# Weighted row sums moved to TensorE, one tile ahead, and the expert plan read for four tiles at once

## The edit

In the chain the weights of the sums are split into three bfloat16 parts whose sum is the float32 weight. ScalarE multiplies the identity by each of them (24 scaled identities of 128x128 per tile), and TensorE forms the sums as 24 matmuls of 512 columns, one tile ahead; ScalarE copies the result to the bfloat16 total. VectorE's 8 operations are gone. The gate's product changes too: ScalarE no longer copies `u` out of PSUM, GpSimd multiplies the silu by the row scale (one operation per block instead of two), and VectorE forms the product with `u` from PSUM, which holds a PSUM pair until then. All four engines have a new order within a step; gate and up are split into blocks 0, 1 and blocks 2, 3. In `tiles_stage` TensorE reads the plan once for four tiles (layers 0 and 1). In layer 1 SyncE does so too, there are eight weight slots in place of four, and the gate-up and down weights of a tile are loaded together.

```diff
-    def read(self, eng, n):
-        row = self.plan[0:1, bass.ds(n, 1), :].rearrange("a n f -> a (n f)")
+    def __init__(self, nc, plan, r):
+        self.nc, self.total, self.count = nc, r.total, r.homes
+        self.loads, self.places = plan
+
+    def read(self, eng, plan, n, count):
+        rows = plan[0:1, bass.ds(n, count), :].rearrange("a n f -> a (n f)")
         return self.nc.values_load_multi_w_load_instructions(
-            row, engines=[eng.engine], min_val=0, max_val=self.total - 1,
+            rows, engines=[eng.engine], min_val=0, max_val=self.total - 1,
             skip_runtime_bounds_check_because="the routing stage writes every field of the row within its bound")[1]
 
     def within(self, value, top):
         return self.nc.s_assert_within(value, 0, top, skip_runtime_bounds_check_because="the routing stage keeps it within")
 
+    def loads_of(self, eng, n, count):
+        v = self.read(eng, self.loads, n, count)
+        bounded = lambda k: (self.within(v[3 * k + EXPERT], self.total - 1), self.within(v[3 * k + LOAD_HOME], self.count - 1),
+                             self.within(v[3 * k + FRESH], 1))
+        return [bounded(k) for k in range(count)]
+
     def load_of(self, eng, n):
-        fields = self.read(eng, n)
-        return self.within(fields[EXPERT], self.total - 1), self.within(fields[HOME], RING - 1), self.within(fields[FRESH], 1)
+        return self.loads_of(eng, n, 1)[0]
 
     def homes(self, eng, n):
-        fields = self.read(eng, n)
-        return self.within(fields[HOME], RING - 1), self.within(fields[OLD_HOME], RING - 1)
+        v = self.read(eng, self.places, n, RING)
+        return [(self.within(v[2 * k + HOME], self.count - 1), self.within(v[2 * k + OLD_HOME], self.count - 1)) for k in range(RING)]
...
             def middle(i):
-                after(pool, t_round, LINKS * i)
                 for b in range(NB):
-                    n = NB * i + b
-                    pool.wait_ge(u_scaled, n + 1)
-                    pool.tensor_tensor(u[:, b, :], u[:, b, :], row_scale[:, F8_INNER + b * NC:F8_INNER + (b + 1) * NC], ALU.mult)\
-                        .then_inc(u_whole, 1)
-                    pool.wait_ge(u_whole, n + 1)
-                    pool.wait_ge(sil_done, n + 1)
-                    pool.tensor_tensor(t[:, b * NC:(b + 1) * NC], sil[:, b, :], u[:, b, :], ALU.mult).then_inc(t_done, 1)
+                    pool.wait_ge(sil_done, NB * i + b + 1)
+                    pool.tensor_tensor(sil[:, b, :], sil[:, b, :], row_scale[:, F8_INNER + b * NC:F8_INNER + (b + 1) * NC], ALU.mult)\
+                        .then_inc(sil_scaled, 1)
...
+            def combine(i):
+                pe.wait_ge(got_in[i % 3], 16 * K * (i // 3 + 1))
+                pe.wait_ge(idents_done, PARTS * K * (i + 1))
+                after(pe, row_kept, i - 2)
+                after(pe, h_kept, i)
+                for k in range(K):
+                    for part_of in range(PARTS):
+                        last = pe.matmul(ps_tok[:, :], scaled_ident[i % 2][:, part_of, k, :], got[i % 3][:, k, :],
+                                         start=k == 0 and part_of == 0, stop=k == K - 1 and part_of == PARTS - 1)
+                last.then_inc(combined, 1)
...
-            def gate_up(i):
+            def gate_up(i, b):
                 pe.wait_ge(qh_kept, i + 1)
-                for b in range(NB):
-                    after(pe, g_scaled, NB * i + b - 1)
-                    after(pe, u_scaled, NB * i + b - 1)
-                    for half, ps in enumerate((ps_g, ps_u)):
-                        for kt in range(CT):
-                            last = pe.matmul(ps[b % 2][:, 0:NC], qhT[i % 2][:, kt, :],
-                                             qwT[:, kt, half * F8_INNER + b * NC:half * F8_INNER + (b + 1) * NC],
-                                             start=kt == 0, stop=kt == CT - 1)
-                    last.then_inc(gu_done, 1)
+                after(pe, t_done, NB * i + b - 1)
+                if b == 2:
+                    after(pe, route_step, PLACED * (i - 1) + KEPT)
+                for half, ps in enumerate((ps_g, ps_u)):
+                    for kt in range(CT):
+                        last = pe.matmul(ps[b % 2][:, 0:NC], qhT[i % 2][:, kt, :],
+                                         qwT[:, kt, half * F8_INNER + b * NC:half * F8_INNER + (b + 1) * NC],
+                                         start=kt == 0, stop=kt == CT - 1)
+                last.then_inc(gu_done, 1)
...
+            combine(0)
             for step in range(TT + 2):
+                if real(step):
+                    turn_total(step)
                 if real(step - 1):
-                    gate_up(step - 1)
+                    gate_up(step - 1, 0)
+                    gate_up(step - 1, 1)
                 if real(step - 2):
                     logits(step - 2)
                     turn_rows(step - 2)
+                if real(step - 1):
+                    gate_up(step - 1, 2)
+                    gate_up(step - 1, 3)
                 if real(step):
-                    turn_total(step)
+                    turn_h(step)
                 if real(step - 2):
                     places(step - 2)
+                if real(step + 1):
+                    combine(step + 1)
                 if real(step - 1):
                     turn_t(step - 1, 0)
-                if real(step):
-                    turn_h(step)
-                if real(step - 1):
                     turn_t(step - 1, 1)
...
-            def gate(i):
-                for b in range(NB):
-                    act.wait_ge(gu_done, NB * i + b + 1)
-                    after(act, t_done, NB * i)
-                    act.activation(u[:, b, :], ps_u[b % 2][:, :], ACT.Copy, scale=hscale[i % 2][:, :]).then_inc(u_scaled, 1)
-                    act.wait_ge(g_scaled, NB * i + b + 1)
-                    act.activation(sil[:, b, :], g[:, b, :], ACT.Silu).then_inc(sil_done, 1)
+            def scale_idents(i):
+                after(act, combined, i - 1)
+                for k in range(K):
+                    for part_of in range(PARTS):
+                        act.activation(scaled_ident[i % 2][:, part_of, k, :], ident_bf[:, :], ACT.Copy,
+                                       scale=part[:, part_of, i * K + k:i * K + k + 1]).then_inc(idents_done, 1)
+
+            def keep_total(i):
+                act.wait_ge(combined, i + 1)
+                after(act, total_turned, i - 1)
+                act.activation(total[i % 2][:, :], ps_tok[:, :], ACT.Copy).then_inc(total_kept, 1)
+
+            def gate(i, b):
+                act.wait_ge(g_scaled, NB * i + b + 1)
+                after(act, t_done, NB * (i - 1) + b + 1)
+                act.activation(sil[:, b, :], g[:, b, :], ACT.Silu).then_inc(sil_done, 1)
...
+            act.wait_ge(parts, 8)
+            scale_idents(0)
+            scale_idents(1)
+            keep_total(0)
             for step in range(TT + 2):
-                if real(step - 1):
-                    gate(step - 1)
-                if real(step - 2):
-                    keep_rows(step - 2)
-                    exponents(step - 2)
                 if real(step):
                     sigmoid_in(step)
                 if real(step - 1):
-                    spread(step - 1, t_round, t, spread_t, tinv20, t_spread)
-                    keep_qt(step - 1, 0)
+                    gate(step - 1, 0)
+                    gate(step - 1, 1)
+                if real(step - 2):
+                    keep_rows(step - 2)
+                if real(step - 1):
+                    gate(step - 1, 2)
+                    gate(step - 1, 3)
                 if real(step):
                     keep_h(step)
+                if real(step - 2):
+                    exponents(step - 2)
                 if real(step - 1):
+                    spread(step - 1, t_round, t, spread_t, tinv20, t_spread)
+                if real(step + 1):
+                    keep_total(step + 1)
+                if real(step + 2):
+                    scale_idents(step + 2)
+                if real(step - 1):
+                    keep_qt(step - 1, 0)
                     keep_qt(step - 1, 1)
...
-            def combine(i):
-                got_i, w = got[i % 3], weight_of[:, i, :]
-                dve.wait_ge(got_in[i % 3], 16 * K * (i // 3 + 1))
-                after(dve, total_turned, i - 1)
-                link = linked(combined, K * i)
-                link(1, dve.tensor_scalar(acc[:, :], got_i[:, 0, :], w[:, 0:1], None, ALU.mult))
-                for k in range(1, K):
-                    dst = total[i % 2] if k == K - 1 else acc
-                    link(k + 1, dve.scalar_tensor_tensor(dst[:, :], got_i[:, k, :], w[:, k:k + 1], acc[:, :], ALU.mult, ALU.add))
...
-            def scale_g(i):
-                for b in range(NB):
-                    dve.wait_ge(gu_done, NB * i + b + 1)
-                    after(dve, t_done, NB * i)
```

(134 more changed lines are left out.)

## What the kernel has to compute

```python
# layer 1
layer_w0 = jax.lax.ragged_dot(sorted_inputs, gate_k, group_sizes, preferred_element_type=jnp.bfloat16)
layer_w1 = jax.lax.ragged_dot(sorted_inputs, up_k, group_sizes, preferred_element_type=jnp.bfloat16)
intermediate = jax.nn.silu(layer_w0) * layer_w1
expert_out = jax.lax.ragged_dot(intermediate, down_k, group_sizes, preferred_element_type=jnp.bfloat16)
unsorted = jnp.take(expert_out, jnp.argsort(sorted_sel), axis=0).reshape(-1, TOP_K, H).astype(jnp.float32)
out = jnp.einsum('tke,tk->te', unsorted, routing_weights.astype(jnp.float32)).astype(jnp.bfloat16)
# layer 2, x = x + out, then the mix
qx, sx, sc = _reorder_quantize_x(xf, up_reorder_index)
g = _qlinear(qx, sx, sc, w_gate, up_reorder_index, out_idx=down_reorder_index)
u = _qlinear(qx, sx, sc, w_up, up_reorder_index, out_idx=down_reorder_index)
t = jax.nn.silu(g) * u
qt, st, sct = _reorder_quantize_x(t, down_reorder_index)
y = _qlinear(qt, st, sct, w_down, down_reorder_index)
```

## The kernel as it stood

| | |
|---|---|
| median of three runs | 3673.23 us (3668.06 to 3680.43) |
| the profiled execution | 3665.83 us, span 3664.3 us, mean granted clock 0.836 |
| PE, PEld busy | 1972.2 us (54%), 1059.3 us (29%) |
| DVE, ACT, POOL busy | 2367.4 us (65%), 1063.4 us (29%), 1797.4 us (49%) |

### Its profile

The page is one execution under the profiler, slowest core; times in us unless marked ns, Lnnn a source line. Parts: engine busy times, 40 slices in busy tenths (PEclk is TensorE's granted clock), DMA queues, the critical chain, the costliest instruction groups (busy, mean ns, idle before and its releaser), DMA issues. The chain is left out here.

```text
span 3664.3 us, 45318 instructions
## 1 busy us (share of the span) xinstructions
PE 1972.2 (54%) x8343; PEld 1059.3 (29%) x8360; DVE 2367.4 (65%) x3312; ACT 1063.4 (29%) x1935; POOL 1797.4 (49%) x1938
## 2 busy tenths in 40 slices
PE   0000004159999999951411077777635444439997
PEld 0000002135555555531201033333313222323332
DVE  5686885138888888856575367777767777731211
ACT  0001000024444444410111056666524443421111
POOL 0003551555555555547057356555567777532332
PEclk9999998579999999985655589999956666669998
DMA  8976778444344343226723265455273222119996
GB/s 212 201 173 127 149 149 300 179 169 145 120 151 137 135 157 115 81 93 177 322 101 116 80 192 175 162 159 183 93 193 99 80 56 57 29 46 259 278 263 182
DMA packets 229974, 558.53 MB, mean 152 GB/s; under 512 B 75261, under 2 KB 100478, under 8 KB 222596
## 3 DMA queue, kind: packets, MB, share of 16 engines
q1 hardware_dynamic: 144868, 317.70, 27.4%
q0 software_dynamic: 60976, 187.20, 17.6%
q10 hardware_dynamic: 24048, 52.70, 6.0%
HBM read 636.95 MB, written 289.52 MB: 253 GB/s over the span
## 5 line engine op out<-in xcount | busy, mean ns | idle before, releaser
L1452 PE MATMUL tiles_ps_g<-tiles_wgu,tiles_xgT 128*128 (+1 forms) x2056 | 621.6, 440 | 47.5 <-issue 22.3
L1470 PE MATMUL tiles_ps_y<-tiles_wd,tiles_midT 128*128 (+2 forms) x1222 | 512.4, 536 | 5.8
L1835 POOL TENSOR_TENSOR all_hT<-all_hT 128x512 f32<-128x512 f32 x192 | 327.8, 1717 | 77.9 <-DVE all_hT L1774 70.4
L1452 PEld LDWEIGHTS tiles_ps_g<-tiles_wgu,tiles_xgT 128*128 128x128 f32 (+2 forms) x2056 | 284.0, 145 | 250.0 <-issue 138.8
L1494 ACT ACTIVATE tiles_xgT<-tiles_ps_x 128x512 bf16<-128x512 bf16 (+2 forms) x353 | 196.9, 558 | 428.1 <-PE tiles_ps_x L1440 427.7
L1420 POOL DMA_DIRECT2D l_y_rows<-tiles_y x289 | 164.3, 568 | 315.0 <-DVE tiles_y L1558 295.4
L732 POOL DMA_INDIRECT l_x_rows<-send_rows,send_picked x208 | 213.0, 1024 | 139.4 <-DVE send_picked L700 76.3
L1452 PE MATMUL tiles_ps_u<-tiles_wgu,tiles_xgT 128*128 x776 | 266.1, 486 | 0.0
L1544 DVE RECIPROCAL tiles_den<-tiles_den 128x192 bf16<-128x192 bf16 x192 | 259.8, 1353 | 6.6
L1470 PEld LDWEIGHTS tiles_ps_y<-tiles_wd,tiles_midT 128*128 128x128 f32 (+2 forms) x1222 | 170.6, 151 | 169.8 <-issue 148.7
L1506 ACT ACTIVATE tiles_sil<-tiles_ps_g 128x384 f32<-128x384 f32 (+1 forms) x161 | 68.2, 424 | 509.4 <-PE tiles_ps_u L1452 341.3
(11 more groups left out here) (302 smaller groups left out, 4617.4 us busy)
## 6 DMA issues: line engine op xcount, KB each, us to landing
tiles_wgu<-l_gate_up SPq DMA_DIRECT2D x97, 1536.0 KB
tiles_wd<-l_down SPq DMA_DIRECT2D x97, 768.0 KB
tiles_wgu<-l_gate_up_bf SPq DMA_DIRECT2D x192, 384.0 KB
l_x_rows<-route_zeros SPq DMA_DIRECT2D x24, 2048.0 KB, 29.7
tiles_wgu<-in_l_gate_up SPq DMA_DIRECT2D x64, 768.0 KB
tiles_wd<-l_down_bf SPq DMA_DIRECT2D x192, 192.0 KB
l_gate_up<-unpack_gate_up_out ACTq DMA_DIRECT2D x68, 384.0 KB
tiles_xg<-l_x_rows SPq DMA_DIRECT2D x97, 256.0 KB, 2.7
```

The source lines that it names most:

```text
L1452: last = pe.matmul(ps[b][:, 0:hi - lo], xgT[t.j][:, kt, :], home(wgu, at, kt)[:, lo:hi], start=kt == 0, stop=kt == CT - 1)
L1470: last = pe.matmul(ps_y[t.j % 2][:, :], midT[t.j][:, c, :], home(wd, at, c), start=c == 0, stop=c == IC - 1)
L1835: add = lambda a, b: pool.tensor_tensor(a, a, b, ALU.add).then_inc(self.sums, 1)
```

## Timing with the edit

About level: a run takes 0.31% less time than it did.

The changed kernel takes 3661.26 us (median of 13 runs, 3654.02 to 3670.47), the kernel before, run beside it, 3672.67 us (13 runs). The ratio is 0.9969 with a 95% interval of 0.9957 to 0.9981: 11.4 us less, where 78 were forecast.

What follows compares the result with a forecast made beforehand. It took layer 0 as bound by TensorE's matmuls, layer 1's tiles next by VectorE's 2.2 us, the chain by GpSimd's order near 34 us a step. 3673 - 50 (layer 1) - 8 (layer 0) - 20 (chain) = 3595 us, range 3525 to 3660.

Steps and rivals of the forecast that it cites:

- VectorE loses about 6 us a step in the chain: Chain: VectorE's sums take 8.3 us in all, four gate products of about 0.6 us come back; about 6 us less a step.
- Little of it reaches the end: Chain: GpSimd's gathers and scatters, with issue gaps, follow the gate's products in order, so not much under 34 us a step.
- A step falls by 1.3 us to 34.3: Chain: from 35.6 us a step to 34.3, 1.3 us less over 16 steps, 20 us.
- The strongest way to a loss: Chain: half-clock sums and queued identities make a step 40 us, chain 70 us more; tiles give 25; 3710 us; slower 0.08.
- The identities take 5 to 6.5 us: Chain: 24 scaled identities on ScalarE, 5 to 6.5 us; 24 matmuls, 5 us at full clock, 10 at half.
- The identities stand ahead of ScalarE's copies of the turned `qt`: Chain, ScalarE's order: the 24 scaled identities come before its copies of the turned `qt`; 5 to 6.5 us estimated.
- The tiles of layer 1 give 50 us: Layer 1's tiles: shared plan reads cut 2.8 us a tile to about 2.5, 0.27 us times 192 tiles, 50 us.
- Layer 0 gives 8 us: Layer 0, filled by TensorE's matmuls: the shared plan read gives perhaps 8 us.

## Afterwards

### Why the prediction was wrong on the chain and in its size

The forecast was 3595 us with a range from 3525 to 3660; it came out at 3661.26, faster by 11.4 us of 3672.67, and just above the range. That it came out faster at all is a near balance: layer 1's tiles gave 36 us and the chain took 31.

**The main cause of the small gain** is the place of ScalarE's scaled identities in the chain. They stand after the copy of a total that waits for the sums, and ahead of the copies of the turned `qt`. With ScalarE's two calls exchanged and nothing else, so that the identities run while TensorE forms the sums, the kernel took 3606.09 us, 55 us less, and the chain's step fell from 36.3 to 32.9 us. As written, the new chain gives back most of what the new tiles save: with the old chain and the new tiles the kernel took 3633.69 us, 28 us less than with both new.

**Step by step:**

- *VectorE loses about 6 us a step in the chain, nearly all on its path.* Right in the main. In the chain's window (2700 to 3230 us) its work fell from 401.42 to 309.16 us. From the start of gate and up to the maximum of `t` a step took 17.5 us before (2826.69 to 2844.22) and takes 12.8 now (2776.81 to 2789.59): 4.7 us less. That is where the gain lies.
- *Little of it reaches the end, because GpSimd's gathers, scatters and gate products can't go much under 34 us a step.* The reason was wrong. GpSimd waited 147.8 us in 480 for the gate's silu in the changed kernel, and with ScalarE's two calls exchanged the step went to 32.9 us while GpSimd still waited 96.1 us in 480 for it. GpSimd wasn't what held the step.
- *A step falls by 1.3 us to 34.3, and the chain gives 20 us.* This is the step that failed. The sum put the identities' place ahead of the copies of `qt` at nothing; on the path it cost 5.0 us a step, and the chain took 31 us more by the traces. From the maximum of `t` to the next gate and up a step took 18.1 us before (2808.62 to 2826.69) and takes 24.8 now (2789.59 to 2814.36): 6.7 us lost against 4.7 won, so a step with sums and identities takes 37.5 us where a step took 35.6. With the identities under the sums the stretch is 20.6 (2801.09 to 2821.67). The identities start behind the sums, at 2798.0 us, and end at 2805.0, while the first blocks of `qt` are turned at 2800.0: 5.0 of their 7.10 us fall on the path. At the chain's start they count once more: the first tile's rounding waited 15.22 us for ScalarE, and the first output row comes 102.9 us after the tiles, not 88.2; with the exchange it is 91.0.
- *The strongest way to a loss: the sums run at the half clock, the identities queue behind them, and a step becomes 40 us.* This named what happened, in part. About ten of the 24 matmuls of the sums ran at the half clock in the step shown (granted clock 0.50, then 1.00), and the sums took 6.99 us, against 5.12 us in a step with the calls exchanged where the clock was full. At the full clock the identities would have started about 1.9 us earlier and the copy of `qt` would still have been about 3 us late. That is an estimate from these rows; no run had the old order at the full clock. By this estimate the loss did not need the half clock, but the clock made it larger.
- *The identities take 5 to 6.5 us, the sums 5 us at the full clock and 10 at the half.* The identities take 7.10 us, 0.296 us each; the spacing of 0.27 us that I took was too small. The Trainium skill, page VectorE: DVE Perf Modes, section on the TRN2 errata, has 224 + FD cycles at 1.2 GHz for a ScalarE operation from SBUF to SBUF, which makes 293 ns for 128 elements, an estimate. The trace agrees with it as the spacing of the identities; the profile shows a single one as 0.384 to 0.401 us long. The sums were placed well: 6.99 us, with TensorE's weight loads 0.43 us apart at first and the last 13 in 2.69 us, 0.21 each, where the granted clock is 0.50 and then 1.00, that is 1.2 and then 2.4 GHz.
- *The identities stand ahead of ScalarE's copies of the turned `qt`.* That order holds on the chip. The Trainium skill, page PSUM — Partial Sum Buffer, section Engine vs sequencer instructions, says that ScalarE's queue is strict FIFO. The trace agrees: the copy of `qt` was free to run from 2800.0 us and ran at 2805.0, behind the last identity.
- *The tiles of layer 1 give 50 us, from 2.8 to 2.5 us a tile.* The mechanism was right, the size too large: 36.4 us, from 2.73 to 2.54. I had counted 2.8 us a tile from a window's matmuls. The reads of both engines bind, not TensorE's first of all: with TensorE alone reading every tile the kernel took 3696.2 us, with SyncE alone doing so (four slots, rows of four numbers, down weights loaded later) 3705.49 us. That is 35 and 44 us more, so each loses nearly all of the gain or more.
- *Layer 0 gives 8 us.* It gave nothing: its last copy starts at 1608.8 us before and after. TensorE is busy 400.00 of 400 us there (1200 to 1600 us), and the reads in its sequencer hide behind matmuls.

The stage of layer 3, which the change doesn't touch, took 343.9 us from its first to its last scatter in the profile before and 350.3 after. In the profiles of six variants of the changed kernel it took 343.5 to 353.1, so this looks like scatter between executions; each was profiled once. It hides 6.4 us of the gain in the two profiled spans (3664.3 and 3665.2), which differ less than the medians.

### What to carry to other kernels

When work moves from a full engine to an idle one, the free time of the new engine isn't enough: write down what stands behind the new work in its queue and when that becomes ready. Work for a later tile belongs ahead of the first wait for another engine, where the engine would stand idle anyway, and not between that wait and a copy on the path; here this one exchange was worth almost five times the whole change. Where two engines each do a read per tile, sharing one alone may show nothing (here a tile stayed at 2.69 and 2.74 us, and fell from 2.73 to 2.54 only with both), so both must be tried together before the idea is dropped.

### What the runs showed of the hardware that was not expected

- A read of three numbers from rows of three is slower on SyncE than a read of four from rows of four. The issue after such a read came 1.56 us after the one before it, against 1.19 us. With four slots, where SyncE makes two such reads a tile and waits for almost nothing, a tile took 3.53 us with rows of three and 2.74 with rows of four, and the kernel 3856.28 and 3705.49 us. Whether the count or the start address of the row does it was not tried. In the change the same rows of three are read twelve numbers at a time, and the gap with the read is 1.71 us once in four tiles (2204.39 to 2206.10 us).
- TensorE's sequencer hides its reads of the plan fully where matmuls fill the engine: in layer 0 the stretch from the first copy of the float32 output (`tiles_y`) to the last takes 797.5 us with one read per tile (811.3 to 1608.8) and 797.6 with one per four (811.2 to 1608.8). It does not where they don't fill it: in layer 1 its read per tile alone costs the kernel 35 us.
